# Transposed score pass of four attention layers as two 49-row tiles of TensorE, two heads side by side

## The chip, the cores and the metric

The kernel runs on one NeuronCore of one Trainium2 chip, as one launch. The metric is the device time of that launch in microseconds (us); lower is better. Before the change it is 1901.42 us, the median of 3 runs.

## What is computed

Two sequences (B = 2) of 1024 tokens with 256 features go through four joined layers: cross attention (x0), self attention (s1), cross attention (x1), an MLP (m1), windowed self attention (w2), cross attention over the top 16 keys (t2), an MLP (m2) and a mixture of experts. All attention has H = 16 heads of D = 16 features. Without the projections, gates and norms, what bears on the change is this:

```python
# self (s1): keys = all 1024 tokens; cross (x0, x1): keys = 77 context tokens;
# window (w2): keys = the 128 tokens of the query's own window
scores = einsum('bqhd,bkhd->bhqk', q, k) / 4
attn   = softmax(scores, axis=-1)
o      = einsum('bhqk,bkhd->bqhd', attn, v)
```

## The kernel before

All engines run programs written out by hand, which meet at semaphores; `schedule` lists the stages, and each engine's block goes through the same list. An attention call is one layer with one sequence, so s1, x0, x1 and w2 make two calls each. Within a call, `attn` takes the heads two at a time: p counts the 8 pairs of heads (HP), j = 0, 1 is the head in the pair.

**Two score passes.** The softmax needs the maximum over the keys of each query. The first pass (`first_pass`: line 652 for self, 659 for cross and window) computes scores with queries on the partitions; VectorE (DVE) takes maxima from PSUM (line 1320 for self, 1322 for the others). For each p one small transpose (`turn`, line 671) puts the 2 x 1024 negated maxima in a row, DVE copies it out (line 1336), and two DMAs on SyncE's queue (line 1813) write it as an additional row of `qs`. The second, transposed pass (`scores`: line 703 for self and cross, line 698 for window) computes keys x queries; since the row with the maxima is part of the contraction, its result is score minus maximum, and ScalarE (ACT, line 1037) takes exp from PSUM into `area`. Then `values` (line 730, window 726; here called V) multiplies with v. The contraction of V is over 128 keys (77 in cross), its output has 32 columns of the array, so four V matmuls (two heads, two halves of the queries) stand in four column tiles of 128 rows x 32 columns.

**The layout of `qs` and `ks`.** q and k are split in a high and a low float16 half, so that one head needs HALF = 49 rows: 16 (high), 16 (low), 1 (the maximum), 16 (high). `qs[:, p, :]` holds the two heads of a pair: j = 0 in partitions 0 to 48, j = 1 in 64 to 112. `ks[:, 2p+j, :]` holds the keys of one head in the same partitions as its queries, and zeros in the others. Every score matmul therefore contracts over all 128 partitions and gets the scores of one head:

```python
mm = pe.matmul(sl[k][0:nk, j * 512:(j + 1) * 512], ks[:, 2 * p + j, at_:at_ + nk],
               qs[:, p, qh * 512:(qh + 1) * 512], start=True, stop=True)
```

**The three slots.** PSUM is split in four slots of 1024 float32 columns (two banks each). During attention, V's outputs take one, and first pass, turn and second pass share the three others in strict turn (`open_slot(..., "third")`): each of them waits until the user three before it has been read, a first pass by DVE, a second pass by ACT. Head j of the second pass writes columns j*512 to j*512+511, so the two heads write different banks.

**The order on TensorE (PE).** In self attention a call has 128 steps (p, 128 keys kt, query half qh). Each step is one second pass of two 512-column matmuls (line 703), then one first-pass unit of two 512-column matmuls (line 652) that belongs to a later pair of heads; 21 units are made ahead, so the last 22 or so steps have no first pass. After every second step comes a V group for two earlier steps:

```python
for i, (p, qh, kt) in enumerate(steps):
    scores(i, p, qh, kt)
    side(ahead[i])
    if qh and i > 1:
        values(i - 3)
```

Cross and window calls have 16 steps, two to a pair of heads; their first-pass unit is 8 short matmuls, and window's second pass is 8 matmuls of 128 columns. t2 has no second score pass. Once for each p, DVE normalizes the output (lines 1382, 1387, 1390, 1391), and SyncE sends it on (line 1829).

Of the kernel before, what the change touches and what calls it, by code (L numbers as in the profile page):

```python
# [5 lines left out]
P = 128  # L6
# [23 lines left out]
HALF = ROWM + 1 + D  # L30
# [147 lines left out]
def side_plan(kind):  # L178


    units, n_steps = len(first_pass_units(kind)), len(steps_of(kind))
    tasks = [("p1", p, u) for p in range(HP) for u in range(units)]
    lead = {"self": units + 5, "cross": 6, "win": 6, "top": 4}[kind]
    start, ahead = tasks[:lead], [[] for _ in range(n_steps)]
    for i, t in enumerate(tasks[lead:]):
        ahead[i].append(t)
    if kind != "top":
        order = [(start, j) for j in range(lead)] + [(row, 0) for row in ahead]
        for p in range(HP):
            after = (p + 1) * units - 1 + (2 if kind == "self" else 1)  # L190
            row, _ = order[min(after, len(order) - 1)]
            j = row.index(tasks[after]) + 1 if after < len(tasks) else len(row)
            row.insert(j, ("t", p))
    return start, ahead


def build(nc, ins, out, marks, stop=None):
# [8 lines left out]
    with ExitStack() as ctx:  # L206
        sems = {}

        def sem(name):
            if name not in sems:  # L210
                sems[name] = ctx.enter_context(nc.semaphore(name))
            return sems[name]
# [7 lines left out]
        def at(name, *key):  # L220

            return marks[(name, *key)] if final else 1

        def sb(name, shape, dt):
            return ctx.enter_context(nc.sbuf_tensor(name, shape, dt))
# [4 lines left out]
        qs = sb("qs", [P, HP, L], F16)  # L230
        ks = sb("ks", [P, H, L], F16)
# [56 lines left out]
        sl = [psum[:, k, :] for k in range(4)] + [psum[:, 2, 512:1024]]  # L288
# [30 lines left out]
        def open_slot(pe, key, k=None, signals=True):  # L319
            if k is None:  # L320
                k = ring[0]
                ring[0] = (ring[0] + 1) % 4
                if k == 2:
                    if seen.get(("opened", 4), 0):
                        pe.wait_ge(sem("free4"), seen[("opened", 4)])
                    seen["whole"] = seen.get(("opened", 2), 0) + 1
            elif k == "third":
                k = (0, 1, 3)[turn_of[0]]
                turn_of[0] = (turn_of[0] + 1) % 3
            elif k == 4 and "whole" in seen:  # L330
                pe.wait_ge(sem("free2"), seen.pop("whole"))
            n = seen.get(("opened", k), 0)
            if n:
                pe.wait_ge(sem(f"free{k}"), n)
            seen[("opened", k)] = n + 1
            seen[("filled", k)] = seen.get(("filled", k), 0) + signals
            seen[("slot", key)] = (k, seen[("filled", k)], n + 1)
            return k
# [175 lines left out]
        def _(pe):  # L514
# [121 lines left out]
            def attn(a, b):  # L636
                kind = ATT[a]["kind"]
                units = first_pass_units(kind)
                nk = S if kind in ("cross", "top") else P
# [41 lines left out]
                def scores(i, p, qh, kt):  # L681

                    if kind == "top":
                        pe.wait_ge(sem("topp"), at("topp", a, b, p, qh))
                    elif kt == 0 and qh == 0:
                        pe.wait_ge(sem(f"mrow{p % MP}"), at(f"mrow{p % MP}", a, b, p))
                    k = open_slot(pe, ("s", a, b, i), "third")
                    if kind == "top":
                        src = top_p[(2 * p + qh) % 4].rearrange("p (j q s) -> p j q s", j=2, q=4)
                        for j in range(2):  # L690
                            for t4 in range(4):
                                lo = j * 512 + t4 * P
                                mm = pe.transpose(sl[k][0:S, lo:lo + P], src[:, j, t4, :], identf[:, :])  # L693
                    elif kind == "win":
                        for t4 in range(4):
                            w = 4 * qh + t4
                            for j in range(2):
                                mm = pe.matmul(sl[k][:, j * 512 + t4 * P:j * 512 + (t4 + 1) * P], ks[:, 2 * p + j, w * P:(w + 1) * P],
                                               qs[:, p, w * P:(w + 1) * P], start=True, stop=True)
                    else:  # L700
                        at_ = kt * P if kind == "self" else b * S
                        for j in range(2):
                            mm = pe.matmul(sl[k][0:nk, j * 512:(j + 1) * 512], ks[:, 2 * p + j, at_:at_ + nk],  # L703
                                           qs[:, p, qh * 512:(qh + 1) * 512], start=True, stop=True)
                    mm.then_inc(sem(f"full{k}"), 1)

                def values(i):
# [26 lines left out]
                start, ahead = side_plan(kind)  # L734
                side(start)
                steps = steps_of(kind)
# [5 lines that stand above are left out]
# [1219 lines left out]
```

## Time and profile before

| | |
|---|---|
| median of 3 runs | 1901.42 us (1899.76 to 1904.48) |
| profiled execution: time | 1896.71 us |
| profiled execution: span from first to last instruction | 1894.9 us |
| busy: PE / PE weight loads / DVE / ACT / POOL | 1438.8 / 762.9 / 1251.3 / 680.9 / 526.4 us |
| mean granted clock of PE | 0.86 of full |
| the two s1 calls, first second-pass matmul to last V matmul | 259.9 to 467.5 us and 526.9 to 735.5 us |
| x0 calls, likewise | 85.0 to 118.5 us and 152.7 to 186.2 us |
| x1 calls, likewise | 766.7 to 800.2 us and 836.1 to 865.2 us |
| w2 calls, likewise | 1020.3 to 1059.8 us and 1113.3 to 1150.6 us |

An engine's busy time is the time in which at least one of its instructions is under way. Matmuls are pipelined: one can start while the last one's results are still on the way to PSUM, so the duration of a single matmul is longer than its distance to the next, and rows that overlap are usual. PE stands for matmuls, PEld for the loads of the stationary operand.

### The profile page before, as it was taken

To read this page: it belongs to the slowest core of one execution; us is meant where nothing else is said; L and a number is where in the kernel's file an instruction comes from. 1 tells how busy PE (TensorE), PEld (TensorE's weight loads), DVE (VectorE), ACT (ScalarE), POOL (GpSimd) and SP (SyncE) were. 2 spreads that over 40 slices of the span, in tenths; PEclk is the share of its full clock that TensorE was granted. 3 is DMA by queue.
4 is the path that set the end of the run, shared out by engine and by line. 5 is a ranking of instruction groups with operands and counts; after the bars stand their busy time and mean duration, and the time that the engine had idled before them with its cause. 6 is when DMAs were issued, how large, how long until landed. Compare 5 with 4: busy or idle time off the path is not lost. (4 is left out here: it accounts for less than half of the span.)

```text
span 1894.9 us, 25370 instructions
## 1 busy us (share of the span) xinstructions
PE 1438.8 (76%) x9073; PEld 762.9 (40%) x9073; DVE 1251.3 (66%) x3124; ACT 680.9 (36%) x820; POOL 526.4 (28%) x388
## 2 busy tenths in 40 slices
PE   2666878888888888667996666456356899899997
PEld 2433612222322223343665454233234366655565
DVE  8467397774687773756546475996996965534443
ACT  0233125557045556333442322332232221334421
POOL 6344034001030001632123731763762710000000
PEclk9797889999889999789997897557556999899998
DMA  5422601000500002231005443002102300000000
GB/s 171 115 67 46 139 3 56 4 7 9 112 2 5 6 6 52 66 64 42 7 17 107 111 89 72 11 7 58 15 7 70 114 6 6 7 1 12 12 12 12
DMA packets 57854, 81.71 MB, mean 43 GB/s; under 512 B 18557, under 2 KB 29058, under 8 KB 57474
## 3 DMA queue, kind: packets, MB, share of 16 engines
q1 hardware_dynamic: 43906, 55.09, 11.5%
q10 hardware_dynamic: 10272, 13.47, 4.0%
q0 software_dynamic: 3552, 11.54, 2.1%
q8 instruction: 73, 1.20, 0.3%
q14 instruction: 51, 0.42, 0.1%
HBM read 52.05 MB, written 17.25 MB: 37 GB/s over the span
## 5 line engine op out<-in xcount | busy, mean ns | idle before, releaser
L1037 ACT ACTIVATE area<-psum 128x1024 f32<-128x1024 f32 (+1 forms) x352 | 348.2, 1021 | 412.0 <-PE psum L703 352.2
L1320 DVE TENSOR_REDUCE mhalves<-psum 128x2 f16<-128x1024 f32 x256 | 309.5, 1226 | 75.8 <-PE psum L652 68.9
L703 PE MATMUL psum<-qs,ks 128*128 128x512 f16 (+1 forms) x640 | 201.8, 406 | 53.9 <-DMA qs<-mt 24.5
L730 PE MATMUL psum<-area,vs 128*32 128x512 f32 (+1 forms) x1408 | 204.7, 657 | 8.1 <-ACT area L1037 4.5
L652 PE MATMUL psum<-ks,qs 128*128 128x512 f16 x512 | 161.2, 400 | 42.6 <-ACT area L1037 25.1
L1656 POOL TENSOR_SCALAR vare<-mv 128x8 f32<-128x8 f32 x16 | 4.0, 248 | 580.2 <-DVE mv L1273 580.2
L518 PE MATMUL psum<-ht,wm 128*128 128x512 f16 x576 | 133.5, 394 | 14.3 <-ACT area L1061 8.4
L703 PEld LDWEIGHTS psum<-qs,ks 128*128 128x128 f16 (+1 forms) x640 | 48.5, 105 | 226.6 <-issue 111.3
L1692 POOL MEMSET qs<- 1x4096 uint32 x10 | 35.1, 3505 | 373.2 <-PE psum L703 355.6
L693 PE MATMUL psum<-identf,vs 128*77 128x128 f32 x256 | 63.7, 429 | 93.3 <-POOL vs L1720 93.3
L659 PE MATMUL psum<-ks,qs 128*128 128x77 f16 (+1 forms) x1024 | 78.5, 240 | 64.0 <-ACT area L1032 22.3
L1322 DVE TENSOR_REDUCE m<-psum 128x8 f16<-128x616 f32 (+1 forms) x96 | 88.1, 934 | 49.9 <-PE psum L659 48.9
L518 PE MATMUL psum<-wm,area 128*128 128x256 f16 (+1 forms) x904 | 114.0, 288 | 6.2 <-DVE area L1560 2.4
L518 PE MATMUL psum<-ht,wa 128*128 128x512 f16 x336 | 87.3, 426 | 27.2 <-issue 27.2
L1246 DVE SCALAR_TENSOR_TENSOR area<-psum,cols,area 128x1024 f16<-128x1024 f32 (+1 forms) x34 | 37.9, 1123 | 103.5 <-ACT area L951 103.5
L518 PE MATMUL psum<-wa,ht 128*128 128x256 f32 (+1 forms) x512 | 96.0, 348 | 11.4 <-DMA ht<-onorm 10.9
L518 PEld LDWEIGHTS psum<-wm,area 128*128 128x128 f16 (+1 forms) x904 | 96.3, 107 | 20.7 <-DVE area L1560 2.7
L659 PEld LDWEIGHTS psum<-ks,qs 128*128 128x128 f16 x1024 | 64.9, 119 | 93.9 <-issue 33.0
L693 PEld LDWEIGHTS psum<-identf,vs 128*77 128x77 f32 x256 | 51.6, 246 | 118.5 <-POOL vs L1720 118.5
L652 PEld LDWEIGHTS psum<-ks,qs 128*128 128x128 f16 x512 | 40.7, 99 | 140.4 <-ACT area L1037 54.6
L518 PEld LDWEIGHTS psum<-ht,wm 128*128 128x128 f16 x576 | 57.6, 101 | 88.9 <-issue 17.9
L518 PEld LDWEIGHTS psum<-wa,ht 128*128 128x128 f32 (+1 forms) x512 | 81.3, 160 | 25.5 <-issue 11.9
(207 smaller groups left out, 2464.2 us busy)
## 6 DMA issues: line engine op xcount, KB each, us to landing
scratch<-area SPq DMA_DIRECT2D x28, 512.0 KB, 5.5
ht<-onorm SPq DMA_DIRECT2D x288, 32.0 KB, 2.0
qs<-scratch SPq DMA_DIRECT2D x60, 128.0 KB, 4.3
qs<-scratch ACTq DMA_DIRECT2D x60, 128.0 KB, 4.3
ks<-scratch SPq DMA_DIRECT2D x24, 128.0 KB, 4.1
ks<-scratch ACTq DMA_DIRECT2D x24, 128.0 KB, 5.9
stage<-in_L_xcond_w_m_dram POOLq DMA_DIRECT2D x12, 256.0 KB, 3.3
stage<-in_L_xcond_e_w_dram POOLq DMA_DIRECT2D x12, 256.0 KB, 3.1
```

The lines of the kernel that those rows point to most:

```text
L518: mm = pe.matmul(dst, lhs, rhs, start=(i == 0), stop=(i == len(pairs) - 1))
L652: mm = pe.matmul(sl[k][:, j * 512:(j + 1) * 512], qs[:, p, t * P:(t + 1) * P], ks[:, 2 * p + j, n * 512:(n + 1) * 512], start=True, stop=True)
L659: mm = pe.matmul(sl[k][:, j * 512 + t4 * nk:j * 512 + (t4 + 1) * nk], qs[:, p, t * P:(t + 1) * P], ks[:, 2 * p + j, at_:at_ + nk], start=T ...
L693: mm = pe.transpose(sl[k][0:S, lo:lo + P], src[:, j, t4, :], identf[:, :])
L703: mm = pe.matmul(sl[k][0:nk, j * 512:(j + 1) * 512], ks[:, 2 * p + j, at_:at_ + nk], qs[:, p, qh * 512:(qh + 1) * 512], start=True, stop=True)
L730: mm = pe.matmul(o[32 * c:32 * c + 32, :], vs[0:nk, vt, 2 * p + j, :], e[qh][0:nk, j, :], start=(kt == 0), stop=(kind != "self" or kt == T ...
L1037: act.activation(pr[0:nk, n % RP, :], src[0:nk, :], ACT.Exp, scale=SCALE).then_inc(free(("s", a, b, i)), 1)
L1246: dve.scalar_tensor_tensor(out=st[:, j % 2, 1, 0:n], in0=src[:, 0:n], scalar=cols[:, col:col + 1], in1=st[:, j % 2, 0, 0:n], op0=ALU.add, ...
L1320: dve.tensor_reduce(mhalves[:, p % 2, n, :, t:t + 1], src, AX.X, ALU.max, negate=True).then_inc(free(("p1", a, b, p, u)), 1)
L1322: dve.tensor_reduce(m16[:, p % MP, :, 4 * u:4 * u + 4], src[:, :, 0:4 * nk].rearrange("p j (q s) -> p j q s", q=4), AX.X, ALU.max, negate= ...
L1656: pool.tensor_scalar(vare[:], mv[:, :, 1], LN_EPS[i], None, ALU.add).then_inc(sem("vare"), mark("vare", i, b))
L1692: pool.memset(v[ROWM:ROWM + 1, :], 0)
```

## The change

Only `scores` on PE changes. The two matmuls of a pair of heads (line 703) and the eight of a window step (line 698) now take as operands only the 49 partitions of their own head, from partition 0 for j = 0 and from 64 for j = 1. In the built program each such matmul has an array tile of 64 rows x 128 columns, at row 0 or at row 64, where it had the array of 128 rows x 128 columns. The first pass, turn, V, every other engine and every buffer are as before; no semaphore changes. 896 matmuls are concerned: 2 x 256 in s1, 4 x 32 in x0 and x1, 2 x 128 in w2.

```diff
@@ scores(i, p, qh, kt)
                             for j in range(2):
-                                mm = pe.matmul(sl[k][:, j * 512 + t4 * P:j * 512 + (t4 + 1) * P], ks[:, 2 * p + j, w * P:(w + 1) * P],
-                                               qs[:, p, w * P:(w + 1) * P], start=True, stop=True)
+                                lo = 64 * j
+                                mm = pe.matmul(sl[k][:, j * 512 + t4 * P:j * 512 + (t4 + 1) * P], ks[lo:lo + HALF, 2 * p + j, w * P:(w + 1) * P],
+                                               qs[lo:lo + HALF, p, w * P:(w + 1) * P], start=True, stop=True)
                     else:
                         at_ = kt * P if kind == "self" else b * S
                         for j in range(2):
-                            mm = pe.matmul(sl[k][0:nk, j * 512:(j + 1) * 512], ks[:, 2 * p + j, at_:at_ + nk],
-                                           qs[:, p, qh * 512:(qh + 1) * 512], start=True, stop=True)
+                            lo = 64 * j
+                            mm = pe.matmul(sl[k][0:nk, j * 512:(j + 1) * 512], ks[lo:lo + HALF, 2 * p + j, at_:at_ + nk],
+                                           qs[lo:lo + HALF, p, qh * 512:(qh + 1) * 512], start=True, stop=True)
                     mm.then_inc(sem(f"full{k}"), 1)
```

The order of the instructions stays the same on every engine; only line numbers move by 2. What changes is how often the array's shape changes from one instruction to the next. This is PE's program at the start of the first s1 call, before the change:

```order
115 L703 MATMUL psum<-qs,ks 128x512 x2
116 L652 MATMUL psum<-ks,qs 128x512 x2
117 L703 MATMUL psum<-qs,ks 128x512 x2
118 L652 MATMUL psum<-ks,qs 128x512 x2
119 L730 MATMUL psum<-area,vs 32x512 x4
```

and this is the same place with it:

```order
115 L705 MATMUL psum<-qs,ks 128x512 x2
116 L652 MATMUL psum<-ks,qs 128x512 x2
117 L705 MATMUL psum<-qs,ks 128x512 x2
118 L652 MATMUL psum<-ks,qs 128x512 x2
119 L732 MATMUL psum<-area,vs 32x512 x4
```

Before, the shape changes twice in this piece that repeats: into V's column tiles and out of them. After, it changes five times: L705 to L652, L652 to L705, L705 to L652, L652 to L732, and L732 to the next L705. In the whole program it changes 528 times before and 914 times after.

## Rows read from the trace of the kernel before

**Rows 1.** Windows (busy us and instruction count of each engine, clock, DMA): both s1 calls, two x, one w2.
```profile
260.00:445.00 185.00, 162.84 (x852) 41.26 (x851) 146.87 (x160) 104.74 (x107) 38.88 (x39) 0.99 0.06 18
445.00:468.00 23.00, 22.25 (x140) 5.03 (x138) 3.66 (x7) 20.89 (x22) 2.63 (x1) 1.00 0.03 7
527.00:713.00 186.00, 164.10 (x852) 41.38 (x851) 145.80 (x160) 104.95 (x107) 16.24 (x11) 0.98 0.02 5
...
766.00:800.00 34.00, 26.88 (x178) 9.83 (x182) 26.86 (x51) 16.10 (x16) 26.56 (x24) 0.75 0.16 42
836.00:865.00 29.00, 21.95 (x178) 9.09 (x182) 21.78 (x49) 16.11 (x16) 17.04 (x12) 0.92 0.09 21
1020.00:1060.00 40.00, 27.71 (x470) 22.69 (x470) 28.61 (x51) 17.45 (x17) 31.66 (x31) 0.85 0.26 66
```

**Rows 2.** Timeline of 3.3 us of the first s1 call: start, duration, instruction, [idle before it]
```profile
402.78 0.61 PE L703 MATMUL psum<-qs,ks 128*128 128x512 f16 x2
403.22 0.59 PE L652 MATMUL psum<-ks,qs 128*128 128x512 f16 x2
403.48 1.94 ACT L1037 ACTIVATE area<-psum 128x1024 f32<-128x1024 f32 x2 [1.38 <-PE psum L703]
403.65 0.59 PE L703 MATMUL psum<-qs,ks 128*128 128x512 f16 x2
403.85 1.23 DVE L1320 TENSOR_REDUCE mhalves<-psum 128x2 f16<-128x1024 f32 x1 [0.74 <-PE psum L652]
404.56 0.60 PE L652 MATMUL psum<-ks,qs 128*128 128x512 f16 x2 [0.31 <-ACT area L1037]
405.09 1.06 PE L730 MATMUL psum<-area,vs 128*32 128x512 f32 x8
406.09 0.39 PE L703 MATMUL psum<-qs,ks 128*128 128x512 f16 x1
```

**Rows 3.** Groups of instructions by line and shape, 300 to 450 us
```profile
L1320 DVE TENSOR_REDUCE mhalves<-psum 128x2 f16<-128x1024 f32 x86 | 105.2, 1228 | 30.4 <-PE psum L652 27.6
L1037 ACT ACTIVATE area<-psum 128x1024 f32<-128x1024 f32 x89 | 87.4, 1022 | 63.3 <-PE psum L703 63.3
L703 PE MATMUL psum<-qs,ks 128*128 128x512 f16 x180 | 54.0, 383 | 6.2 <-DVE mhalves L1320 3.2 <-ACT area L1037 3.0
L652 PE MATMUL psum<-ks,qs 128*128 128x512 f16 x170 | 50.9, 381 | 10.3 <-ACT area L1037 10.3
```

**Rows 4.** Timeline, PE alone, four matmuls of V
```profile
353.72 0.64 PE L730 MATMUL psum<-area,vs 128*32 128x512 f32 x4
```

**Rows 5.** One line's instructions (L730): durations in ns, min/median/max
```profile
L730 PE MATMUL psum<-area,vs x1408: 589/617/1063, 93.5 to 1443.3; 128*32 128x512 f32 x128, 77*32 77x512 f32 x48
```

**Rows 6.** Timeline, PE alone, in the expert stage, and line 896's durations in ns
```profile
1691.85 0.49 PE L518 MATMUL psum<-ks,area 128*128 128x256 f16 x3
1692.27 0.69 PE L896 MATMUL psum<-wm 3*128 3x256 f32 x2
1692.89 0.39 PE L518 MATMUL psum<-ks,area 128*128 128x256 f16 x2
...
L896 PE MATMUL psum<-wm x32: 374/426/478, 1692.3 to 1874.8; 3*128 3x256 f32 x32
```

**Rows 7.** Timeline of the first s1 call after its last first-pass unit
```profile
452.07 4.95 ACT L1037 ACTIVATE area<-psum 128x1024 f32<-128x1024 f32 x5
...
452.42 1.04 PE L703 MATMUL psum<-qs,ks 128*128 128x512 f16 x4
...
453.38 1.06 PE L730 MATMUL psum<-area,vs 128*32 128x512 f32 x8
...
454.38 1.04 PE L703 MATMUL psum<-qs,ks 128*128 128x512 f16 x4
```

**Rows 8.** Timeline, PE alone, of the second x1 call
```profile
841.99 0.63 PE L703 MATMUL psum<-qs,ks 128*77 128x512 f16 x2 [0.69 <-ACT area L1037]
842.46 0.45 PE L659 MATMUL psum<-ks,qs 128*128 128x77 f16 x8
842.83 1.07 PE L730 MATMUL psum<-area,vs 77*32 77x512 f32 x8
843.83 0.62 PE L703 MATMUL psum<-qs,ks 128*77 128x512 f16 x2
...
845.62 0.41 PE L703 MATMUL psum<-qs,ks 128*77 128x512 f16 x1 [0.73 <-ACT area L1037]
```

## The prediction

> **What bounds the kernel now.** I read the windows by stage first. In the 185 us of the first s1 call that still have a first pass, PE is busy 162.8 us, DVE 146.9 and ACT 104.7, at a granted clock of 0.99; the second call is the same [rows 1]. The change touches 512 matmuls there and 384 elsewhere, so s1 decides. No engine is full, so the bound is a loop, and the timeline shows which. One turn of it is two steps, from the second pass at 402.78 to the next one behind V at 406.09: 3.31 us [rows 2]. In it the reader is to see:
> - Second pass, first pass and second pass follow each other 0.44 and 0.43 us apart: two matmuls that stream 0.22 us each, without a gap.
> - Then PE stands still until 404.56. That first pass needs the slot of the second pass of 402.78: its results are there 0.61 us after its start (403.39), ACT starts 0.09 later (403.48), reads for 1.02 [rows 3], and PE goes on 0.05 to 0.06 after that. Sum: 0.61 + 0.09 + 1.02 + 0.06 = 1.78 us from start to start, where PE's own work fills 1.30.
> - First pass to V takes 0.53, V to the next second pass 1.00.
> So the loop is 1.78 + 0.53 + 1.00 = 3.31, of which 0.61 is the second pass: 0.22 for its first matmul, 0.39 until the last result of the other one.
>
> **What the change removes.** If the two tiles run side by side, the second matmul no longer waits for the first. V's four column tiles do this already: four matmuls of 0.617 us are over in 0.64 [rows 4, 5], so they start 0.01 apart. The nearest row for two row tiles is this one, and I take it: the two start 0.01 apart, the results are there after 0.40 instead of 0.61, and the second pass holds PE for 0.23 instead of 0.44. The other end is 0.22 apart, one after the other as now, a gain of nothing. The Trainium skill (TensorE: Matmul & The Clock Gate, Part 3) gives matmuls in different row groups a distance of about 4 ns; no run here shows row tiles side by side, and by 4 instead of 10 ns the sum would be the same.
>
> **What the change adds.** Each change of the array's shape has a price. Full array to column tiles: the two matmuls of 404.56 take 0.60, so the other one starts at 404.78 and has streamed by 405.00; V starts at 405.09 [rows 2]: 0.09 us. Back: V's last matmuls start 1.06 - 0.59 = 0.47 after its first [rows 2, 5] and stream 0.43 to 0.45; the next second pass comes at 1.00: again 0.08 to 0.10. There is one tile of few rows in this trace, line 896. The last of three 256-column matmuls (0.11 apart, 0.28 each) starts at 1692.06 and has streamed by 1692.17; line 896 starts at 1692.27 [rows 6]: 0.10. I take 0.10 for each. Below, the end is 0, if the load hides; above it is 0.26: waiting for the last result (0.38 after a start) rather than for the end of its stream (0.22), and a weight load of 0.10 behind that. In s1 there are three more changes for each two steps.
>
> **Sum for s1.** With these, PE's chain in a turn is 0.23 + 0.10 for the second pass, 0.44 + 0.10 for the first, 0.33 again: 1.20 us. ACT's chain is 0.40 + 0.09 + 1.02 + 0.06 = 1.57. So PE still waits for the slot, 0.37 where it was 0.48, and this wait is what hides all three changes of shape; if it were gone they would cost 0.30 a turn. The turn becomes 1.57 + 0.53 + 1.00 = 3.10: **0.21 less**. DVE reads two first passes a turn, 2.46 us [rows 3], and fits. A call has 53 turns with a first pass. They do not all go by this loop: the stretch of 185 us is 3.49 for each, 0.18 over 3.31, because once in 8 turns the small transpose takes a slot (which DVE empties) and DVE spends some 2 us on normalizing. There PE or DVE sets the pace and I count nothing, for 2 turns of 8: a gain of 2 x 0.21 on PE meets 3 x 0.10, and DVE gains nothing. 6 x 0.21 = 1.26 for each 8 turns, 6.6 times: 8.3 us a call. Behind the last first pass, PE sets the pace: 452.42 to 454.38 is 1.96 [rows 7], four matmuls of the second pass, 0.10, and V with 1.00. The row of ACT gives five activations in 4.95; two at once take 1.94 [rows 2], so the second starts 0.92 after the first, and two cannot take less than 1.84. PE alone would do it in 1.54; ACT is late next. 11 turns x 0.12 = 1.3. Both calls: 2 x (8.3 + 1.3) = **19.2 us**.
>
> **Sum elsewhere.** In x1 a pair of heads takes 845.62 - 841.99 = 3.63 us [rows 8]. Of its two steps, the one of 843.83 (1.79 to the next) waits for ACT's release of its slot and gains 0.21; the other one (1.84) is PE's own chain, in which 0.21 meets two changes of shape: 0. At most 8 x 0.21 = 1.7 a call, at least 0, as DVE has 22 to 27 of 29 to 34 us and a DMA stands between turn and second pass. I take 1.2, four calls: 4.8 us. In w2 the eight short matmuls (0.45 us together at most) may halve, in the same loop: 0.5 a call, **1 us**. Together 19.2 + 4.8 + 1.0 = 25.0 us. The profiled execution took 1896.7 us; less 25.0 it is 1871.7. It lies 4.7 us under the median of the runs shown, so against that median I expect **1876 us**, a gain of 1.3%.
>
> **Bounds.** Most: every turn gains 0.21 (2 x 11.1), the ends of the calls 2.6, x 6.8, w2 7 (half of 0.45 in 32 steps): 39 us, 1862. Least: the rivals.
>
> **The rivals.** About 0.3% (5.7 us) is what a measurement of this kernel can tell from no change.
> - *A: the row tiles do not overlap* (slower). V's tiles write different partitions; these two write the same 128 partitions, only in different banks, and no row shows that. Then the second pass still takes 0.61 and the changes of shape come on top. In an ordinary turn they are hidden (0.54 three times is 1.62, under 1.78); in 2 of 8 turns they cost 3 x 0.10, so in 26 turns of both calls: 8 us. In x, at 0.10 for each pair of heads, 3. 1901.4 + 11 = 1912. It decides from the point where the second matmul starts over 0.06 later than the first, where PE's chain sets the pace, and loses everywhere once the second pass holds PE over 0.6. For it: the one untested step. Against: four tiles of another cut do overlap. 12%.
> - *B: each change of shape that a row tile takes part in costs 0.26* (slower). If that holds between row tile and full array alone, PE's chain is 0.49 + 0.70 + 0.49 = 1.68, above ACT's 1.57, and the turn is 1.68 + 0.53 + 1.00 = 3.21; the 80 turns of both calls that go by the loop gain 8 us, the 26 others lose 3 x 0.26 - 0.42 = 0.36 each, 9 us, and the ends give 2.6: 1900. If V's changes cost as much, 3.21 becomes 3.53 and all 106 turns lose another 0.32: 1934. Between them I put it at 1915. Line 896 speaks against it. The Trainium skill has the rule that speaks for it: changing the tiling mode, not just the tile, drains TensorE (TensorEngine Tiling, § Key Properties); the row of line 896 shows a price, but 0.10 and not 0.26. 8%.
> - *C: the granted clock falls in s1.* It is 0.99 there, and 0.75 to 0.92 in x, where PE waits more [rows 1]. With shorter second passes PE waits more in s1 too. A turn at half clock is PE-bound: the streams double (0.44, 0.88, 0.44, 0.88, 1.7 with 0.5 of changes, 4.9 us instead of 3.1). Were one turn in ten so, 11 x 1.8 = 20 us of the 25 would go: 1896. 8%.
> - *D: the tile of 49 rows is handled as the full array*, with nothing won or paid: 1901. The program says 64 rows, so 6%.
>
> **How the numbers follow.** Forecast 66%, A 12, B 8, C 8, D 6. The predicted time is the forecast's. The range goes from its upper bound, 1862, to 1906, which takes in C, D and the mild ends of A and B, with most of B and A left out. Faster: forecast, C and a little of B, 0.75. Same: D and the mild ends of A and B, 0.11. Slower: 0.14.
>
> **What would show it.** Right: the two matmuls of the second pass start about 0.01 us apart and take 0.40 together; next to each a gap of 0.10; a turn of 3.1 us with a wait for ACT of some 0.37 left in it; the call of 207.6 us near 198; the end of a call at 1.84 a turn with ACT without a gap; clock still near 1. Wrong: a pair of 0.6 us (A), gaps of 0.2 and more and no wait for ACT (B), a clock under 0.95 in s1 (C), the same rows as before (D). The mechanism would also be wrong if the turn were 3.1 but the group of eight no shorter, as DVE then sets the pace.

## The result and the profile after

The changed kernel takes 1891.37 us (median of 5 runs, 1887.97 to 1893.09), the kernel before 1899.76 us beside it (5 runs). The ratio is 0.9948, 95% interval 0.9933 to 0.9963: 0.5% faster (0.4 to 0.7), where 1.3% was forecast. The profiled execution took 1890.63 us with a span of 1888.8 us, 6.1 us less than that of before.

First the stretches that the forecast counted, in the windows of the profile after (columns as in [rows 1]): the first s1 call with and without first pass, both x1 calls, the first w2 call.

```profile
264.00:438.00 174.00, 149.57 (x834) 30.61 (x833) 143.75 (x158) 103.76 (x105) 38.88 (x39) 0.97 0.07 19
438.00:461.00 23.00, 20.06 (x145) 3.87 (x145) 5.81 (x9) 21.49 (x24) 1.90 (x1) 1.00 0.03 7
...
749.00:783.00 34.00, 31.93 (x182) 9.44 (x182) 25.10 (x51) 15.99 (x16) 27.59 (x24) 0.50 0.17 44
818.00:852.00 34.00, 31.24 (x182) 9.48 (x182) 24.72 (x50) 15.99 (x16) 16.95 (x12) 0.50 0.09 20
1005.00:1045.00 40.00, 28.09 (x454) 20.58 (x458) 27.43 (x53) 17.45 (x17) 31.05 (x31) 0.67 0.30 68
```

The stretch of 185 us is now some 174 long. The reader is to see the last but two columns: in s1 the granted clock is 0.97 to 1.00, hardly under the 0.99 to 1.00 of before, in x1 it is 0.50, the lower of the two levels (1.2 GHz), from one end of the call to the other, where it was 0.75 and 0.92, and in w2 0.67 where it was 0.85 [rows 1]. PE is busy 31.9 and 31.2 us in the x1 calls with much the same number of instructions; it was 26.9 and 22.0.

The timeline after, one turn of the first s1 call, from one second pass behind V to the next (start, duration, instruction):

```profile
400.70 0.39 PE L705 MATMUL psum<-qs,ks 49*128 49x512 f16 x2
...
401.03 0.60 PE L652 MATMUL psum<-ks,qs 128*128 128x512 f16 x2
401.20 1.94 ACT L1039 ACTIVATE area<-psum 128x1024 f32<-128x1024 f32 x2 [1.17 <-PE psum L705]
...
401.56 0.39 PE L705 MATMUL psum<-qs,ks 49*128 49x512 f16 x2
401.67 1.23 DVE L1322 TENSOR_REDUCE mhalves<-psum 128x2 f16<-128x1024 f32 x1 [0.63 <-PE psum L652]
...
402.27 0.60 PE L652 MATMUL psum<-ks,qs 128*128 128x512 f16 x2 [0.32 <-ACT area L1039]
...
402.81 1.06 PE L732 MATMUL psum<-area,vs 128*32 128x512 f32 x8
...
403.81 0.39 PE L705 MATMUL psum<-qs,ks 49*128 49x512 f16 x2
```

The two matmuls of a second pass take 0.39 us together, so the tiles run side by side. 0.33 after its start comes the first pass, 0.53 after that the next second pass: 0.10 for each change of shape. PE still waits for ACT's release: from this second pass to the next first pass it is 0.71 us, of which PE's own work is 0.33, so 0.38 is waiting. (The 0.32 in the row counts only from the end of the last result; the same figure was 0.31 in [rows 2].) The turn is 403.81 - 400.70 = 3.11 us; it was 3.31 [rows 2].

The end of the same call, without first pass:

```profile
449.73 5.66 ACT L1039 ACTIVATE area<-psum 128x1024 f32<-128x1024 f32 x6
...
451.03 0.11 PEld L705 LDWEIGHTS psum<-qs,ks 49*128 49x128 f16 x4 [0.84 <-issue]
451.04 0.60 PE L705 MATMUL psum<-qs,ks 49*128 49x512 f16 x4
...
452.87 0.60 PE L705 MATMUL psum<-qs,ks 49*128 49x512 f16 x4
```

1.83 us a turn instead of 1.96 [rows 7], with ACT at work without a break.

And PE in the first x1 call, one pair of heads:

```profile
761.82 0.65 PE L705 MATMUL psum<-qs,ks 49*77 49x512 f16 x2
762.39 0.70 PE L659 MATMUL psum<-ks,qs 128*128 128x77 f16 x8
763.02 0.28 PE L671 MATMUL psum<-identh,m 128*16 128x128 f16 x1
763.64 0.65 PE L705 MATMUL psum<-qs,ks 49*77 49x512 f16 x2 [0.34 <-ACT area L1039]
764.22 0.70 PE L659 MATMUL psum<-ks,qs 128*128 128x77 f16 x8
764.85 1.94 PE L732 MATMUL psum<-area,vs 77*32 77x512 f32 x8
766.71 0.65 PE L705 MATMUL psum<-qs,ks 49*77 49x512 f16 x2
```

4.89 us for a pair of heads where [rows 8] have 3.63. V takes 1.94 where it took 1.07, the short first pass 0.70 for 0.45, and the second pass, two at once, 0.65, no less than the 0.62 of two in a row at the full clock.

That pair of heads is dearer, but the call is not 1.26 us longer for each of its eight. From the first second pass to the last V, the first x1 call takes 32.7 us, where it took 33.5, and the second x1 call, to which [rows 8] belong, takes 33.5, where it took 29.1. In the first call of the kernel before, PE stood still for up to 3.35 us at a time; in the changed kernel no wait inside this call is longer than 0.4, so the longer matmuls have taken the place of waits.

Where the 6.1 us of the two profiled executions come from, between the first layer-norm instructions (DVE) that open each part; the second part of x1 and w2 has the norms and projections that follow it:

| us | before | after | difference |
|---|---|---|---|
| x0 and x1 | 303.7 | 309.9 | +6.2 |
| s1 | 502.9 | 482.1 | -20.8 |
| w2 | 161.7 | 167.4 | +5.7 |
| all the rest | 926.6 | 929.5 | +2.9 |

So s1 won what was forecast, and 11.9 us, over half of it, was given back in x and w2, where 5.8 us of gain had been counted. The 2.9 us of the rest are no more than its scatter: that part takes 925 to 933 us over all kernels below.

The lower clock is not one execution's. The mean granted clock of the whole kernel is 0.816 to 0.825 in all five runs of the changed kernel, and 0.843 to 0.860 in the 66 runs of the kernel before that stand beside the experiments.

### The profile page after: what moved, and what is told of

Same layout as the page of the kernel before. It is cut to its first block and busy times, and to the rows that moved or that the text cites. A ratio compares the mean times of both kernels' runs of the same rounds, so it can differ in the third digit from the quotient of the medians.

```text
span 1888.8 us, 25370 instructions
## 1 busy us (share of the span) xinstructions
PE 1440.6 (76%) x9073; PEld 742.0 (39%) x9073; DVE 1251.5 (66%) x3124; ACT 679.8 (36%) x820; POOL 526.5 (28%) x388
## 5 line engine op out<-in xcount | busy, mean ns | idle before, releaser
L732 PE MATMUL psum<-area,vs 128*32 128x512 f32 (+1 forms) x1408 | 230.0, 733 | 9.1 <-ACT area L1039 5.2
L652 PE MATMUL psum<-ks,qs 128*128 128x512 f16 x512 | 161.7, 401 | 46.4 <-ACT area L1039 24.6
L705 PE MATMUL psum<-qs,ks 49*128 49x512 f16 (+1 forms) x640 | 137.7, 441 | 46.4 <-DMA qs<-mt 17.9
L659 PE MATMUL psum<-ks,qs 128*128 128x77 f16 (+1 forms) x1024 | 88.0, 259 | 68.4 <-DMA qs<-scratch 23.1
L705 PEld LDWEIGHTS psum<-qs,ks 49*128 49x128 f16 (+1 forms) x640 | 31.5, 102 | 245.8 <-issue 105.6
L659 PEld LDWEIGHTS psum<-ks,qs 128*128 128x128 f16 x1024 | 68.3, 129 | 103.5 <-issue 36.5
L518 PE MATMUL psum<-ks,area 128*128 128x256 f16 x672 | 82.7, 281 | 11.7 <-issue 6.7
```

What stands on the lines that cost most here:

```text
L518: mm = pe.matmul(dst, lhs, rhs, start=(i == 0), stop=(i == len(pairs) - 1))
L652: mm = pe.matmul(sl[k][:, j * 512:(j + 1) * 512], qs[:, p, t * P:(t + 1) * P], ks[:, 2 * p + j, n * 512:(n + 1) * 512], start=True, stop=True)
L659: mm = pe.matmul(sl[k][:, j * 512 + t4 * nk:j * 512 + (t4 + 1) * nk], qs[:, p, t * P:(t + 1) * P], ks[:, 2 * p + j, at_:at_ + nk], start=T ...
L705: mm = pe.matmul(sl[k][0:nk, j * 512:(j + 1) * 512], ks[lo:lo + HALF, 2 * p + j, at_:at_ + nk], qs[lo:lo + HALF, p, qh * 512:(qh + 1) * 51 ...
L732: mm = pe.matmul(o[32 * c:32 * c + 32, :], vs[0:nk, vt, 2 * p + j, :], e[qh][0:nk, j, :], start=(kt == 0), stop=(kind != "self" or kt == T ...
```

## The experiments

"Beside" names the median of the kernel before, measured together with the run.

**Layer by layer.** Theory G: the granted clock takes back in x and w2 what s1 wins. The row tiles are put in one layer at a time; in self alone:

```diff
+ lo, n_ = (64 * j, HALF) if kind == "self" else (0, P)
- ks[lo:lo + HALF, ...], qs[lo:lo + HALF, ...]
+ ks[lo:lo + n_, ...],   qs[lo:lo + n_, ...]
```

> Row tiles in self attention (s1) alone, the array in full for the second pass of x0, x1 and w2. Theory G (given back through the clock: s1 won its 20 us, and in x0, x1 and w2 the row tiles keep the granted clock at half for longer): the two s1 calls take 198 us each as in the changed kernel, x0, x1 and w2 return to the calls and clocks of before (0.75 to 0.92 in x), the whole 18 to 21 us faster than before, near 1880. Rival P (the low clock behind s1 is a matter of when the stages fall in time, whatever the instructions are): the stretch after s1 stays at half clock, and the kernel is near 1891. Rival Q (changes of shape cost more in x and w2 than in s1): as G for the time, but the clock in x would not differ between the kernels.

Measured: 1883.36 us beside 1900.26, ratio 0.9913 (0.9895 to 0.9931), 17 us faster (13 to 20), where 18 to 21 were expected; s1 482.4 us, as with the whole change, x 305.0. P falls: behind the faster s1, x1 and w2 keep their times (121.0 and 161.1 us, before 121.6 and 161.7). The first x0 call came at a clock of 0.63, lower than the 0.75 to 0.92 that G expected, with nothing changed in it or ahead of it.

The same edit with "cross":

> Row tiles in the two cross attentions (x0, x1) alone. Theory G: x calls and what stands right behind them at a granted clock of 0.5 for nearly the whole call, as in the changed kernel; s1 and w2 as before; 5 to 9 us slower than before. Rival P: s1 is not faster here, so the stages lie where they lay before, and the clocks are those of before; within 2 us. Rival Q: the same 5 to 9 us slower, but with the clock of before in x and gaps of more than 0.10 us at the changes of shape.

Measured: 1904.82 beside 1900.26, ratio 1.0034 (1.0016 to 1.0051); x 312.2 us, 8.5 more than before. The clock is 0.50 in all four calls, as G had it; P, with the clocks and the time of before, falls. Q falls as far as it wanted the clock of before, but a change of shape is dearer at the low clock: 0.14 us (below). And with the window alone:

> Row tiles in the windowed attention (w2) alone. If the sum of parts holds (changed kernel 8 us faster; self alone 17 faster, cross alone 5 slower), w2 is what is left: some 4 us slower than before, with more half clock in the w2 calls than the 38 + 24 us of before. Rival: w2 costs nothing by itself and the rest lies in where the stages fall in time after s1 and x: within 1 us.

Measured: 1909.63 beside 1905.77, ratio 1.0022 (1.0000 to 1.0043). The three ratios together make -0.31%, against -0.52% for the whole change, within the intervals. For w2 alone the case is weaker: over the 14 kernels of this study in which w2 is untouched, its part took 161 to 170 us, so the +5.7 of the table is hardly more than its own scatter, and the 173.3 of this kernel lies 3 us outside it. The second w2 call says more: 40.4 us in the changed kernel and 40.6 here, at clocks of 0.71 and 0.67, where the untouched calls took 35.5 to 39.8 at 0.80 or more. For x the case is clear: untouched 299.5 to 305.0 us (five kernels), with row tiles in the second pass and nothing else 309.9 and 312.2.

**Is it the clock, or the changes of shape?** The windows around the two x0 calls, which lie ahead of everything that s1 moves, in three kernels. Before:

```profile
75.00:125.00 50.00, 27.85 (x224) 12.60 (x224) 35.32 (x73) 21.89 (x21) 31.57 (x25) 0.82 0.32 84
150.00:195.00 45.00, 30.66 (x202) 12.01 (x203) 33.77 (x65) 20.59 (x20) 23.98 (x14) 0.77 0.14 28
```

self alone (x0 as before):

```profile
75.00:125.00 50.00, 35.74 (x212) 13.75 (x213) 33.74 (x69) 17.37 (x17) 28.64 (x25) 0.61 0.31 87
150.00:195.00 45.00, 31.62 (x248) 14.97 (x248) 34.48 (x73) 20.38 (x20) 24.13 (x14) 0.77 0.21 42
```

cross alone:

```profile
75.00:125.00 50.00, 37.94 (x227) 14.48 (x224) 34.32 (x72) 19.63 (x20) 31.37 (x25) 0.51 0.33 84
150.00:195.00 45.00, 36.99 (x213) 13.40 (x210) 32.91 (x69) 18.28 (x18) 23.93 (x14) 0.50 0.19 33
```

With the same instructions in x0 the clock of the first window lies between 0.61 and 0.82 from one kernel to another, of the second between 0.73 and 0.86 (five kernels). With row tiles both were 0.50 to 0.53. So the clock of x was on the edge before, and the change pushed it over. What of the change does it? First, fewer rows at an unchanged duration: both heads at row 0, where they do not overlap. This kernel reads zeros for the second head of each pair and gives a wrong result.

```diff
+ lo, n_ = (0, HALF) if kind == "cross" else (0, P)
```

> Cross attention alone: both heads of the second pass read rows 0 to 48, so both matmuls stand in the same row tile and cannot run side by side. Head 1 gets zeros for its scores; all instructions, waits and sizes stay. PE streams as long as before in the second pass (0.43 us for two), with 49 rows instead of 128, and the changes of shape are those of the changed kernel. If the clock falls because fewer rows work (G-rows): x at 0.5 as in the changed kernel, 8 to 15 us slower than before. If it falls because the second pass streams for a shorter time (G-time): clock in x as before, only the changes of shape, 1 to 4 us slower. Rival Q: 8 us or more slower at the clock of before.

Measured: 1930.21 beside 1900.26, 1.0154 (1.0133 to 1.0175), clock 0.53 and 0.53 in the two windows. The time lies far over each expectation. At the low clock the two matmuls of a second pass take 1.07 us, one after the other, instead of 0.65 side by side; for 64 second passes that is 27 us, and 25 is what this kernel takes over cross alone. From the start of such a second pass to the first pass behind it is 1.00 us, of which the two matmuls stream 0.86: 0.14 for the change of shape at the low clock. G-rows is borne out in the clock, not yet against other causes, as the changes of shape are in it too. With real data in both tiles, the pair issued twice:

```diff
- for j in range(2):
+ for j in (0, 1, 0, 1) if kind == "cross" else (0, 1):
```

> Cross attention alone in row tiles, the pair of matmuls of each second pass issued twice over (the same results twice), so that the second pass streams 0.43 us as before, with real data in both tiles. G-rows (few rows let the clock fall): 0.5 through the x calls as in e2_cross, and 5 to 15 us slower than e2_cross for the added 0.43 us at half clock in 64 second passes. Rival (the zeros of head 1 in e4 were what let the clock fall there, and a second pass of full duration with real data holds it): x clock 0.75 to 0.9, within 4 us of before.

Measured: 1929.52 beside 1905.77, 1.0131 (1.0092 to 1.0169), clock 0.53 in both windows. By the two ratios it is 18 us slower than cross alone, over the 5 to 15 expected. The zeros were not it. Then the changes of shape without fewer rows:

```diff
+ if kind == "cross":
+     pe.matmul(sl[k][0:nk, 0:16], ks[0:HALF, 2 * p, at_:at_ + nk],
+               qs[0:HALF, p, qh * 512:qh * 512 + 16], start=True, stop=True)
  for j in range(2):
      ...
```

> Cross attention alone, the second pass over the full array as before, with one more matmul in front of it each time: 49 rows, 16 columns, in a row tile, overwritten by the full one. It puts the changes of shape in without taking rows away. G-rows: the clock in x stays at 0.74 to 0.9 as before; only the time of the small matmul and of two changes is added to 64 second passes, 0.3 us each at most and partly hidden, 3 to 12 us slower than before. Rival (the changes of shape, which empty the array, are what lets the clock fall): 0.5 through the x calls as in e2_cross and 15 us slower or more.

Measured: 1935.76 beside 1905.77, 1.0155 (1.0110 to 1.0201), and the windows of x0:

```profile
75.00:125.00 50.00, 39.31 (x219) 16.35 (x216) 28.50 (x64) 16.26 (x16) 24.20 (x23) 0.50 0.30 85
150.00:195.00 45.00, 34.11 (x216) 16.46 (x218) 25.20 (x58) 11.72 (x12) 17.08 (x12) 0.56 0.29 49
```

G-rows falls as the whole cause: all rows are there, and the clock goes to 0.50 all the same. The control has the same small matmul over the full array (all rows of `ks` and `qs`, no change of shape):

> Control for e8_cross_touch: the same additional 16-column matmul ahead of each second pass of cross, but over all 128 rows and in the full array, so that no change of shape is added. Theory S: clock in x as before (0.74 to 0.82 in the windows of 75 to 125 and 150 to 195 us), within 4 us of before. Rival T (any small thing that delays the second pass tips these stages into the half clock): 0.5 through x and some 15 us slower or more.

Measured: 1915.76 beside 1905.65, 1.0057 (1.0042 to 1.0072), clock 0.63 and 0.65. Between the two: over the 4 us of theory S, well under the 15 of T. And with a column tile in place of the row tile, between head 0 and head 1:

> Second passes of cross in the full array, and between head 0 and head 1 of each a 16-column matmul in a column tile (128 rows x 32 columns), overwritten by head 1's: 656 changes of shape, none of them with a row tile. Theory S for any shape: half clock through x as in e8_cross_touch, 25 us or more slower. Theory R (only row tiles do it): clock as before, only the price of two changes and the small matmul, 64 x 0.25 us or less, 5 to 15 us slower.

Measured: 1942.07 beside 1905.65, 1.0179 (1.0151 to 1.0206), clock 0.53 and 0.54. So no special trait of row tiles is needed. Within the four calls of x the clock is 0.50 in both kernels with added changes of shape, and 0.64 to 0.69 in the control: here changes of shape do lower the clock. But the control, which adds work and no change, lies under the 0.76 to 0.92 of before too. Last the other way round: both passes of cross in row tiles, which leaves hardly a change of shape more than before (532 in the program, 528 before):

> Cross attention alone, first and second pass both in row tiles: 532 changes of shape in the program where before has 528, e2_cross 576 and e8_cross_touch 608. Theory S (it is the changes of shape, as e8_cross_touch says, that let the clock fall in x): x clock back at 0.74 or more, x calls shorter than before, 2 to 8 us faster. Theory L (less work of PE in the x calls, by shorter passes or by an array that stands still at a change, lets it fall): even less streaming here, so 0.5 through x, 3 to 10 us slower than before.

Measured: 1905.96 beside 1905.65, 1.0005 (0.9985 to 1.0024), and

```profile
75.00:125.00 50.00, 32.95 (x224) 11.28 (x224) 35.49 (x72) 21.21 (x21) 31.56 (x25) 0.56 0.33 90
150.00:195.00 45.00, 32.02 (x199) 10.50 (x200) 34.26 (x67) 20.36 (x20) 23.92 (x14) 0.54 0.15 31
```

S falls in turn as the whole cause: the clock is at 0.56 and 0.54. The clock came as L said, the time did not: L had 3 to 10 us more, and the kernel takes the same time within -3 to +5 us. x takes 307.7 us, 2.7 over the longest untouched one, in one execution; that this is a loss is not shown. What is shown is that the shorter passes won nothing in x.

**The calls of x one by one.** What the clock costs can be read without any change in x. Five kernels (before, self alone, window alone, and two below that change only s1) have the same instructions in x, and their calls came out at different clocks. From the first second pass to the last V:

| call | cross untouched, five kernels, by falling clock | changed kernel, at 0.50 | cross alone, at 0.50 |
|---|---|---|---|
| first x0 | 33.5 us at 0.88, 34.1 and 34.4 at 0.80, 35.2 at 0.70, 38.2 at 0.63 | 35.2 | 34.1 |
| second x0 | 28.9 at 0.92, 29.5 to 29.6 at 0.85, 33.5 at 0.77 | 33.6 | 33.2 |
| first x1 | 33.5 to 34.3 at 0.75 to 0.76, 35.3 at 0.69 | 32.7 | 33.6 |
| second x1 | 29.1 at 0.92, 29.5 to 29.9 at 0.84 to 0.85 | 33.5 | 34.1 |

Three of these calls as rows (columns as in [rows 1]), one of before, one of self alone, one of the changed kernel:

```profile
836.10:865.20 29.10, 22.15 (x179) 9.09 (x182) 21.88 (x49) 16.11 (x16) 17.04 (x12) 0.92 0.09 21
...
84.90:123.10 38.20, 31.52 (x179) 11.11 (x182) 24.46 (x41) 17.37 (x17) 25.07 (x23) 0.63 0.16 41
...
818.10:851.60 33.50, 30.84 (x181) 9.48 (x182) 24.30 (x49) 15.99 (x16) 16.95 (x12) 0.50 0.09 19
```

In each call the same instructions take longer where the clock is lower. Longer waits may lower the clock as well, but they are not the whole of it: the same matmuls keep PE busy 31.5 of 38.2 us in the second row and 22.2 of 29.1 in the first. With row tiles the first calls come out much as before in spite of the low clock, and the second calls, which mostly ran at 0.84 to 0.92 in 29 to 30 us, lose 4: that is where the loss of x sits. Within one call of the kernel before, the first of x1, both levels can be seen. V and the second pass took 1.07 and 0.63 us until PE had to wait 3.35 us for DVE; right behind this wait they took 1.94 and 1.03:

```profile
780.63 1.07 PE L730 MATMUL psum<-area,vs 77*32 77x512 f32 x8
781.62 0.63 PE L703 MATMUL psum<-qs,ks 128*77 128x512 f16 x2
...
785.88 0.22 PE L671 MATMUL psum<-identh,m 128*16 128x128 f16 x1 [3.35 <-DVE m L1322]
786.03 1.03 PE L703 MATMUL psum<-qs,ks 128*77 128x512 f16 x2
...
787.72 1.94 PE L730 MATMUL psum<-area,vs 77*32 77x512 f32 x8
```

The kernel before shows the same as a whole: of its 66 runs, the 11 with a mean clock of at most 0.848 have a median of 1911.8 us, the 10 with 0.857 or more one of 1898.7.

**Holding the clock.** If the low clock is what costs, work that only fills PE's waits should give time back. From the third second pass of each cross call on, two 512-column matmuls of weights with weights, into the PSUM half that the next V overwrites, ahead of the wait for the slot. V's own wait for that half to be read by DVE moves ahead of them (in the lines left out):

```diff
+ if kind in ("cross",) and i >= 2:
+     ...
+     fill = wa[:, ATT[a]["half"], 0:512].bitcast(F16)
+     for _ in range(2):
+         pe.matmul(sl[2 + 2 * ((p - 1) % 2)][:, 0:512], fill[:, 0:P], fill[:, 512:1024], start=True, stop=True)
  k = open_slot(pe, ("s", a, b, i), "third")
```

> Cross attention alone with the second pass in row tiles as in e2_cross, and ahead of each second pass from the third on two more 512-column matmuls over the full array (weights times weights, written to the PSUM half that the next V group overwrites), which PE can do while it waits for ACT's release of the slot. Theory L (the clock falls in x because PE has less to do there, and this clock is the whole of what x gives back): clock in x well above the 0.51 of e2_cross, 0.8 or more; then row tiles show their own gain, and the kernel is within 4 us of before or faster, although PE has 48 us more to stream. Rival C2 (x gives time back through the changes of shape and not through the clock): whatever the clock does, the added 0.43 us for each second pass comes on top, and it is 10 us or more slower than e2_cross.

> The same two additional matmuls with the second pass of cross over the full array, as before. Theory L: clock at 0.8 or more in x; with clock held in both, e13_cross_fill is faster than this one by the second pass, 0 to 8 us. If the clock does not rise here either, additional work does not hold it, and this one is slower than before by 10 us or more.

Measured: over the full array 1904.45 beside 1906.66, 0.9996 (0.9975 to 1.0016); with row tiles 1937.53, 1.0165 (1.0114 to 1.0216). The windows from the start of the first x0 call to that of the second, and the same for x1. With the full array:

```profile
80.20:150.40 70.20, 49.30 (x332) 25.68 (x332) 41.89 (x81) 24.11 (x23) 31.48 (x25) 0.84 0.34 74
765.80:835.30 69.50, 51.32 (x332) 26.64 (x332) 44.07 (x81) 22.10 (x22) 31.61 (x25) 0.82 0.31 65
```

with row tiles:

```profile
78.70:148.50 69.80, 51.55 (x332) 23.40 (x332) 41.28 (x81) 24.11 (x23) 31.38 (x25) 0.77 0.33 76
771.20:852.30 81.10, 66.80 (x332) 26.89 (x332) 45.47 (x82) 22.33 (x22) 31.36 (x25) 0.61 0.27 56
```

and with row tiles and no filling (cross alone):

```profile
79.20:152.40 73.20, 54.03 (x304) 24.44 (x304) 42.73 (x81) 23.98 (x23) 31.37 (x25) 0.62 0.34 72
765.50:835.50 70.00, 53.86 (x304) 24.33 (x304) 43.76 (x82) 21.98 (x22) 31.58 (x25) 0.60 0.30 66
```

As a way to win time it failed. As a measurement it speaks: with filling and row tiles the four calls of x have the same instructions, and take 34.4 us at a clock of 0.78, 36.8 at 0.66, 39.8 at 0.67 and 45.5 at 0.50. In the call at 0.78 the added matmuls (14 times two, 6 us) cost nothing against cross alone (34.1 us), so rival C2, by which they come on top whatever the clock does, falls there; the kernel as a whole is far slower, as C2 had it and L had not, because the clock held in one call of four. Filling holds the clock over the full array, at 0.89 to 0.93 in the four calls, and the kernel's time stays the same; x as a whole takes 307.3 us, about as far over before as in the kernel with both passes tiled.

**Rival A as a kernel.** Self alone, both heads at row 0, so that nothing overlaps (the second head of each pair gets zeros for its scores, and the result is wrong):

> Self attention alone, both heads of the second pass at rows 0 to 48 (head 1 gets zeros for its scores): no overlap, 49 rows, and the changes of shape of the changed kernel. This is rival A of the prediction on purpose. If only overlap and changes count, at a clock near 1: second pass 0.61 us as before, ordinary turns hidden under ACT's chain, 5 to 8 us slower than before in all. If few rows let the clock fall even where PE is as busy as in s1, the s1 calls show long stretches at half clock and cost far more, 50 us or over.

Measured: 1914.82 beside 1905.77, 1.0053 (1.0029 to 1.0077), 10 us slower, s1 515.6 us for 502.9, clock 1.00 from 300 to 450 us. PE's rows, one turn:

```profile
403.23 0.60 PE L704 MATMUL psum<-qs,ks 49*128 49x512 f16 x2
403.77 0.60 PE L652 MATMUL psum<-ks,qs 128*128 128x512 f16 x2
404.31 0.60 PE L704 MATMUL psum<-qs,ks 49*128 49x512 f16 x2
405.01 0.60 PE L652 MATMUL psum<-ks,qs 128*128 128x512 f16 x2
405.55 1.07 PE L731 MATMUL psum<-area,vs 128*32 128x512 f32 x8
406.55 0.39 PE L704 MATMUL psum<-qs,ks 49*128 49x512 f16 x1
```

0.54 apart, three times, one wait of 0.16 left, and the turn is 3.32, where it was 3.31: the changes of shape hide under ACT's chain in the ordinary turn, as the prediction had it. The loss must then come from the others. 49 rows alone hardly lower the clock where PE has as much to do as in s1 (0.96 and 0.97 over the two calls, 0.99 and 0.98 before).

**A version that beats both.** In s1, first pass and second pass both in row tiles, so that neither of them changes the shape for the other:

```diff
- mm = pe.matmul(sl[k][:, j * 512:(j + 1) * 512], qs[:, p, t * P:(t + 1) * P],
-                ks[:, 2 * p + j, n * 512:(n + 1) * 512], start=True, stop=True)
+ lo = 64 * j
+ mm = pe.matmul(sl[k][:, j * 512:(j + 1) * 512], qs[lo:lo + HALF, p, t * P:(t + 1) * P],
+                ks[lo:lo + HALF, 2 * p + j, n * 512:(n + 1) * 512], start=True, stop=True)
```

> Self attention alone, both score passes in row tiles, so that three of the five changes of shape in a turn go and the first pass is 0.21 us shorter too. Where the loop of ACT's slot sets the pace (0.40 + 0.09 + 1.02 + 0.06 = 1.57 us, plus first pass 0.33, plus V 1.00) a turn takes 2.90 us instead of 3.10, but DVE has 2.46 us and some 0.3 for its other work in it, so it is nearly full. G: s1 calls at 186 to 190 us if the clock holds (0.96 or more), 40 us faster than before in all, near 1862. If shorter PE work is what lets the clock fall, s1 shows half clock in places, and the kernel is slower than e1_self.

Measured: **1860.27 us** beside 1900.26, ratio 0.9783 (0.9761 to 0.9805), 2.2% faster than before, on the expected 1862. s1 takes 463.4 us. The two passes now follow each other 0.22 us apart, and 0.10 us is left only at V (0.32 from first pass to V, 0.22 of them the first pass):

```profile
399.65 0.38 PE L653 MATMUL psum<-ks,qs 49*128 49x512 f16 x2
399.87 0.38 PE L705 MATMUL psum<-qs,ks 49*128 49x512 f16 x2
401.08 0.39 PE L653 MATMUL psum<-ks,qs 49*128 49x512 f16 x2 [0.84 <-ACT area L1039]
401.40 1.07 PE L732 MATMUL psum<-area,vs 128*32 128x512 f32 x8
```

The window of the first s1 call shows DVE as the fullest engine and a clock that starts to give:

```profile
255.00:440.00 185.00, 140.75 (x957) 28.09 (x953) 149.67 (x166) 120.54 (x124) 38.77 (x39) 0.93 0.07 19
```

The same in all layers, t2's first pass with it:

> Both score passes of all layers, t2's first pass too, in row tiles: 578 changes of shape. Theory S: x and w2 at least as fast as before, s1 as in e6_self_both (40 us won): near 1855, faster than e6_self_both (1860). Theory L: x and w2 at half clock, 10 to 20 us of the 40 given back: 1870 to 1880.

Measured: 1861.16 beside 1905.65, 0.9767 (0.9748 to 0.9787): neither of the two, 1855 or 1870 to 1880, since x took 308.3 us and w2 162.9 at clocks of 0.50 and 0.60 to 0.64 in the calls: little lost and nothing won. So a low clock alone does not make w2 slow; its two calls (37.0 and 35.9 us) are among the shortest here when both passes are tiled. With filling in cross:

> Both score passes in row tiles in self and cross, full array in w2, and the two additional matmuls in cross. If they hold the clock in x (0.8 or more), x wins what row tiles are worth, up to 10 us, on top of the 40 us of e6_self_both: 1850 to 1858. If not, x is slower and the kernel takes 1865 or more.

Measured: 1875.94 beside 1906.66, 0.9866 (0.9809 to 0.9924): the second case, x at 322.2 us.

## Why the prediction went wrong

- *What bounds the kernel*, the loop of s1 through ACT's slot: right. The turn was forecast at 3.10 and is 3.11; the wait left in it at 0.37 and is 0.38, counted the same way.
- *What the change removes*: the second pass in 0.40, it is 0.39.
- *What the change adds*: 0.10 for each change of shape; it is 0.10 in both directions at the full clock. The Trainium skill's rule of the drain (TensorEngine Tiling, § Key Properties) holds in that there is a price; in the ordinary turn of s1 it is hidden.
- *Sum for s1*: 19.2 us forecast, 20.8 in the profile, 17 (13 to 20) as a ratio of runs with s1 alone. The end of the call 1.84 a turn, it is 1.83. Each call near 198; they take 198.2 and 197.9.
- *Sum elsewhere*: **this step failed.** It counted 4.8 us of gain in x and 1.0 in w2 at the clocks of before. x lost 6.2 and w2 5.7 in the profile; with x alone in row tiles the kernel is 6 us slower (3 to 10). The rows on which I rested were taken at the full clock (the second pass in 0.63), while [rows 1] gave 0.75 for the whole of the other x1 call. The sum had no term for the clock of x. It fell to 0.50 in all four calls; at that level V costs 1.94 and not 1.07, the 0.21 us of a shorter second pass is small beside that, and the second x1 call, 29.1 to 29.9 us in the five kernels with x untouched, takes 33.5. (The second x0 call takes 33.6, where four of the five had 28.9 to 29.6; the profile of before had 33.5.)
- *Rival C* named the mechanism and put it in the wrong place. It said itself that the clock is 0.75 to 0.92 in x, where PE waits more, and then charged the fall to s1, at 8%. s1 kept 0.97 and 0.98 over its two calls. In these kernels the shorter PE chain lowered the clock where it already wavered, and hardly where it stood at 0.99.
- *Rival A*, built as a kernel: 8 us in s1 forecast; the kernel is 10 us slower (5 to 15), s1 12.7 in the profile.

What stays open is which property of PE's work decides the clock in x. In the calls themselves, fewer rows and shorter passes without additional changes of shape put it at 0.50; so do changes of shape with all rows there; one small full-array matmul puts it at 0.64 to 0.69; two large ones left it at 0.89 to 0.93, but only over the full array. Neither less work nor more changes of shape alone explains all four. Nor is it settled how much of the loss in w2 is of this kind, since w2 scatters by 9 us without being touched.

## What to carry to other kernels

Two heads of 49 rows side by side were worth it here where PE's pass stands in the loop that sets the pace and PE is near its full clock: each second pass gave 0.21 us, and putting both passes in the same shape gave as much again. Before shortening PE's work anywhere, read the granted clock of every stage the edit touches: a stage at 0.75 to 0.9 runs partly at either level, so each matmul in it has two prices, and the edit can move all of it to the dearer one; so make the edit by stages, and keep it where the clock holds.

## What the hardware showed unexpectedly

- Less work on PE won no time: cross with both passes in row tiles had shorter passes and, but for 4, the same changes of shape as before, and its calls ran at a clock of 0.50 instead of 0.76 to 0.92. The kernel took the same time (-3 to +5 us).
- The same instructions at different clocks: one call of x took 33.5 us at 0.88 and 38.2 at 0.63 in two kernels that do not differ there.
- 28 additional 512-column matmuls in a cross call cost the kernel nothing over the full array, at clocks of 0.89 to 0.93 in the calls. The Trainium skill says that the throttled state is the default and that activity releases it (TensorE: Matmul & The Clock Gate, Part 1). The filling over the full array agrees; the one additional small matmul, at 0.64 to 0.69 where before had 0.76 to 0.92, and the same filling with row tiles, at 0.50 to 0.67 in three of four calls, show that additional work alone did not keep the clock up.
- Matmuls in the same shape of array follow each other without a gap even when they are row tiles of different passes, 0.22 us apart, while each change of shape costs 0.10 us at the full clock, the same for rows and for columns, in and out, and 0.14 at the low one.
